# A three-stage transformer block on one core: the first stage's loads and order rebuilt, and the first expert block's weights split during the last narrowing

## What was changed

In the first stage, all eight groups of rows have a buffer of their own and are requested at the start (`rows_in`), with the constants that are needed late behind them. The query, key and value weights pass through `lt`, requested once the second group has landed; W1 and W2 are loaded into the buffers of late row groups and split later, between the pieces of the routing work on GpSimd, in pieces of 512 columns. The first window is split straight from `xt` in SBUF (`split_first_window`), with no trip through DRAM. VectorE takes one of the two copies of each turned group, ScalarE keeps the other. TensorE's order of the lead is interleaved: queries, keys, and the turns of groups 5 to 7, with the first scores ahead of the second gate product; copies of groups 4 to 7 wait for `xw_split`. ScalarE runs a Sqrt and an Exp on dummy data ahead of use.

At the third stage, the split of block 0's gate and up weights is issued between the last sums of the dense part, the turn of its rows stands between narrow products 1 and 2, biases and down weights are requested after the last wide product, and `wait_dense_done` moves behind these.

```diff
-LEAD = ["Q0", "Q1", "K0", "K1", "K2", "K3"] + V + ["BO"]
+LEAD = ["Q0", "Q1", "K0", "K1", "K2", "K3", "V0", "V1", "BO", "V2", "V3", "V4"]
...
-SMALL = 9
+SMALL, LATE = 3, 6
...
-        wraw = tile("wraw", [2, KC * F1])
-        xg = tile("xg", [XB, GT, D])
         lt = tile("lt", [2, GN])
+        xg_a = tile("xg_a", [GH, GT, D])
+        xg_b = tile("xg_b", [GH, GT, D])
...
+        gs, hf = (tile(n, [4, BT]) for n in ("gs", "hf"))
+        gu_s = [tile(n, [2, GUW], F32R) for n in ("gu_s1", "gu_s0")][::-1]
         dw_s = tile("dw_s", [2, 2, DWW], F32R)
+        xt_h, xt_l = (tile(n, [2, KC, BT], F32R) for n in ("xt_h", "xt_l"))
...
-            eng.wait_ge(wraw_split, len(DENSE))
+
+        def rows_in(g):
+
+            return (xg_a if g < GH else xg_b)[:, g % GH]
+
+        def raw_dense(n):
+
+            if n < 3:
+                return lt[:, n % 2, :]
+            return xg_b[:, 2 * (n - 3):2 * (n - 2)].rearrange("p g t d -> p (g t d)")
+
+        def wait_copied(eng, groups):
+
+            for copied in xt_copied:
+                eng.wait_ge(copied, groups)
         @block.sync
         def _(sp):
-            for g in range(XB):
-                sp.dma_start(xg[:, g], x_g[g]).then_inc(xg_loaded[g], 16)
...
+            def load_rows(g):
+                sp.dma_start(rows_in(g), x_g[g]).then_inc(xg_loaded[g], 16)
...
+            def load_late():
+                sp.dma_start(masks[:, :, :].rearrange("p n c -> p (n c)"), const[:, C_W:C_ALL]).then_inc(late_loaded, 16)
+                sp.dma_start(wo_s[:, :, :], wo.rearrange("(c p) n -> p c n", p=P)).then_inc(late_loaded, 16)
+                for n in range(4):
+                    sp.dma_start(rowb[:, n, :], rows[n:n + 1, :].to_broadcast([P, D])).then_inc(late_loaded, 16)
+
+            def load_small():
+                sp.wait_ge(gate_zero, 1)
+                sp.dma_start(gate_s[:, :, 0:E], gate).then_inc(small_loaded, 16)
+                sp.dma_start(gb_b[:, :], rows[4:5, 0:E].to_broadcast([P, E])).then_inc(small_loaded, 16)
+                sp.dma_start(col[:, :], cols).then_inc(small_loaded, 16)
...
             def store_xt(g):
-                sp.wait_ge(xt_copied, g * KC + KC)
+                wait_copied(sp, g + 1)
                 sp.dma_start(xt_dram[:, :, WIN + g * GN:WIN + (g + 1) * GN], xt[:, g % GH]).then_inc(xt_stored[g % GH], 16)
-            def load_again(g):
-
-                sp.wait_ge(xn_ready, g * GT + GT)
-                sp.dma_start(xg[:, g % XB], x_g[g + XB]).then_inc(xg_loaded[g % XB], 16)
...
-            for g in range(XB):
-                load_again(g)
+            load_rows(0)
+            sp.dma_start(cst[:, :], const[:, 0:C_W]).then_inc(const_loaded, 16)
+            for g in range(1, GH):
+                load_rows(g)
+            load_small()
+            for g in range(GH, NG):
+                load_rows(g)
+            load_late()
+            for g in range(GH + 1):
                 store_xt(g)
-            sp.wait_ge(pads_filled, 32)
-            for g in range(2):
+            for g in range(3):
                 sp.wait_ge(xt_stored[g], 16)
-            load_group(0)
-            for g in range(XB, NG):
+            load_group(1)
+            for g in range(GH + 1, NG):
                 store_xt(g)
-            sp.wait_ge(xt_stored[2], 16)
-            sp.wait_ge(xw_split, 1)
-            load_group(1)
+            fill_pad()
             for n in range(FILLS):
                 fill(n)
             wait_first_done(sp)
             load_residual(0)
+            sp.wait_ge(pads_filled, 16)
...
-            wait_dense_done(sp)
-            store_out(NG - 1)
+            b, n = m_use(f"F{FC1 - 1}", CLOSING)
+            sp.wait_ge(m_full[b], n + 1)
             load_bias(0, 0, False)
             load_bias(1, 1, False)
             load_dw(0, 0, False)
+            load_dw(1, 1, False)
+            wait_dense_done(sp)
+            store_out(NG - 1)
             load_gu(2, 0)
-            load_dw(1, 1, False)
...
             def load_dense(n):
                 src, _, chunks, width = DENSE[n]
-                if n >= 2:
-                    pool.wait_ge(wraw_split, n - 1)
-                pool.dma_start(wraw[:, n % 2, 0:chunks * width].rearrange("p (c n) -> p c n", c=chunks),
-                               src.rearrange("(c p) n -> p c n", p=P)).then_inc(wraw_loaded[n % 2], 16)
+                if n == 2:
+                    pool.wait_ge(wraw_split, 1)
+                if n >= 3:
+                    pool.wait_ge(xn_ready, (GH + 2 * (n - 2)) * GT)
+                pool.dma_start(raw_dense(n).rearrange("p (c n) -> p c n", c=chunks),
+                               src.rearrange("(c p) n -> p c n", p=P)).then_inc(wraw_loaded[n], 16)
             nc.gpsimd.memset(gate_s[:, :, :], 0.0).then_inc(gate_zero, 1)
-            load_dense(0)
...
             def split_window(g, cs):
-                pool.wait_ge(win_loaded, g * 16 + 16)
+                pool.wait_ge(win_loaded, g * 16)
...
-            for n, (_, dst, chunks, width) in enumerate(DENSE):
-                if n + 1 < len(DENSE):
-                    load_dense(n + 1)
-                else:
-                    split_window(0, slice(0, WN))
-                pool.wait_ge(wraw_loaded[n % 2], 16 * (n // 2 + 1))
-                w = wraw[:, n % 2, 0:chunks * width]
+            def split_first_window():
+                pool.wait_ge(zrec_ready, 2)
+                for part in (xw_h, xw_l):
+                    nc.gpsimd.tensor_copy(part[:, :, 0:WIN], zrec[:, 0:KC * WIN].rearrange("p (k s) -> p k s", k=KC)).then_inc(xw_zero, 1)
+                for g, to, of in ((0, slice(WIN, WIN + GN), slice(0, GN)), (1, slice(WIN + GN, WN), slice(0, WIN))):
+                    wait_copied(pool, g + 1)
+                    for k in range(KC):
+                        nc.gpsimd.tensor_copy(xw_h[:, k, to], xt[:, g, k, of]).then_inc(first_hi, 1)
+                    pool.wait_ge(first_hi, g * KC + KC)
+                    for k in range(KC):
+                        ins = nc.gpsimd.tensor_tensor(xw_l[:, k, to], xt[:, g, k, of], xw_h[:, k, to].bitcast(F32), ALU.subtract)
+                pool.wait_ge(xw_zero, 2)
+                ins.then_inc(xw_split, 1)
+                nc.gpsimd.sem_inc(xw_hi, 1)
+
+            def split_dense(n):
+                _, dst, chunks, width = DENSE[n]
+                pool.wait_ge(wraw_loaded[n], 16)
+                w = raw_dense(n)
                 hi, lo = (dst[:, part].rearrange("p c n -> p (c n)") for part in range(2))
-                nc.gpsimd.tensor_copy(hi, w).then_inc(wraw_hi, 1)
+                pieces = [slice(at, at + GN) for at in range(0, chunks * width, GN)]
+                for cs in pieces:
+                    ins = nc.gpsimd.tensor_copy(hi[:, cs], w[:, cs])
+                ins.then_inc(wraw_hi, 1)
                 pool.wait_ge(wraw_hi, n + 1)
-                nc.gpsimd.tensor_tensor(lo, w, hi.bitcast(F32), ALU.subtract).then_inc(wraw_split, 1)
+                for cs in pieces:
+                    ins = nc.gpsimd.tensor_tensor(lo[:, cs], w[:, cs], hi[:, cs].bitcast(F32), ALU.subtract)
+                ins.then_inc(wraw_split, 1)
+            pool.wait_ge(xg_loaded[1], 16)
+            load_dense(0)
+            load_dense(1)
+            split_dense(0)
+            load_dense(2)
+            split_dense(1)
+            split_dense(2)
+            split_first_window()
+            load_dense(3)
+            load_dense(4)
...
+            pool.wait_ge(late_loaded, 16 * LATE)
             add_bias(0)
+            split_dense(3)
...
             assert done[0] == ROUTE_SLOTS
+            split_dense(4)
...
             def copy_group(g):
                 act.wait_ge(xt_full, g + 1)
                 if g >= GH:
                     act.wait_ge(gate_full, 1)
+                    act.wait_ge(xw_split, 1)
                     act.wait_ge(xt_stored[g % GH], 16)
-                for k in range(KC):
-                    nc.scalar.activation(xt[:, g % GH, k, :], bank[2 * (g % 2) + k][:, :], ACT.Copy).then_inc(xt_copied, 1)
+                nc.scalar.activation(xt[:, g % GH, 0, :], bank[2 * (g % 2)][:, :], ACT.Copy).then_inc(xt_copied[0], 1)
...
-            act.wait_ge(const_loaded, 16)
-            sqrt_group(0)
-            for g in range(NG):
-                if g + 1 < NG:
-                    sqrt_group(g + 1)
-                normalise_group(g)
-                if g >= 1:
-                    copy_group(g - 1)
-                if g == GH + 2:
-                    copy_logits(0)
-            copy_group(NG - 1)
-            copy_logits(1)
...
-            act.wait_ge(small_loaded, 16 * SMALL)
-            nc.scalar.activation(nbq[:, :], col[:, 0:KC], ACT.Copy, scale=-SCALE).then_inc(nbq_ready, 1)
-            act.wait_ge(nbq_ready, 1)
-            for c in range(KC):
-                q_copy(LEADING, c)
-            for j in range(WT):
-                v_copy(LEADING, j)
+            act.wait_ge(sd_warm, 1)
```

(187 more changed lines are left out.)

13 lines of the change are left out of this document (4 added, 9 removed).

## The program it belongs to

```python
xn = layernorm(x)                                  # x: 1 x 4096 x 256, f32
# attention block on xn: 8 heads of 32, window 64, each query sees |i - j| <= 64
q, k, v = xn @ Wq + bq, xn @ Wk + bk, xn @ Wv + bv
a = softmax(mask(q @ k.T * scale)) @ v
t = layernorm(xn + a @ Wo + bo) * gamma + beta
attn = t + gelu(t @ W1 + b1) @ W2 + b2             # W1: 256 x 1024
# 8 experts, each token uses its best two, F = 816
w, idx = top2(softmax(xn @ gate_w.T + gate_b))     # weights normalised
moe = sum over the two of w * (silu((xn @ gp_w.T + gp_b) * (xn @ up_w.T + up_b)) @ down_w.T + down_b)
out = x + attn + moe
```

## The kernel as it stood

| what | value |
|---|---|
| time, median of 3 (lowest to highest) | 1128.77 us (1127.62 to 1131.9) |
| the profiled execution, its own time | 1132.38 us |
| its span | 1130.3 us |
| mean granted TensorE clock | 0.971 |
| TensorE matmuls busy | 1041.0 us (92%) |
| VectorE / ScalarE / GpSimd busy | 832.5 / 833.1 / 746.8 us |
| DMA bytes | 98.36 MB |

### Profiler output for the unedited kernel

One profiled execution on the slowest core, in us unless ns is written; L12 is line 12 of the kernel. 1 busy time (PEld: TensorE's weight loads), 2 busy tenths in 40 slices (PEclk: granted clock), 3 DMA queues, 4 the chain that ended last, 5 costly groups with the idle time before them and its releaser, 6 DMA issues.

```text
span 1130.3 us, 29452 instructions
## 1 busy us (share of the span) xinstructions
PE 1041.0 (92%) x8776; PEld 960.2 (85%) x8776; DVE 832.5 (74%) x1930; ACT 833.1 (74%) x1988; POOL 746.8 (66%) x1037
## 2 busy tenths in 40 slices
PE   1778989999999999988899999999999999999994
PEld 1556868787878787868899999999999999999993
DVE  4278566666666666665788888888888888888871
ACT  3665768686868686864788888887878887888781
POOL 5325656363636363522578888887888888888885
PEclk8789999999999999999899999999999999999998
DMA  9692011120201010411621222234621263125520
GB/s 314 225 314 71 25 58 60 43 63 34 65 33 65 33 42 33 167 57 52 233 57 28 37 37 37 37 95 133 212 63 29 37 181 69 31 37 157 163 49 2
DMA packets 62773, 98.36 MB, mean 87 GB/s; under 512 B 9425, under 2 KB 52433, under 8 KB 61073
## 3 DMA queue, kind: packets, MB, share of 16 engines
q1 hardware_dynamic: 47648, 78.16, 21.8%
q0 software_dynamic: 15088, 19.75, 9.3%
HBM read 130.13 MB, written 37.50 MB: 148 GB/s over the span
## 4 chain that ended last, share of the span: by engine, by line
PE 53%; ACT 9%; issue 8%; DVE 7%; POOL 7%; DMA 4%; POOLq 1%; DVEq 0%; ACTq 0%
PE bank L1279 14%; PE bank L1281 14%; PE bank L1280 14%; POOL ht L641 4%; DMA out_dram<-ys,dest 3%; DVE sm L1045 3%; PE bank L1379 2%; ACT sm L754 2%; PE bank L1417 2%; PE bank L1389 2%; PE bank L1410 2%; POOL out_dram L653 1%; PE bank L1576 1%; PE bank L1610 1%; DVE wide_share L1054 1%
## 5 line engine op out<-in xcount | busy, mean ns | idle before, releaser
L1279 PE MATMUL bank<-xt_h,gu_s 128*128 128x256 f32 (+1 forms) x1014 | 290.4, 286 | 7.7 <-DVE hf L1215 5.8
L641 POOL TENSOR_TENSOR ht<-hf,ht 128x256 fp32r<-128x256 f32 (+1 forms) x273 | 248.4, 919 | 60.9 <-ACT ht L858 50.1
L1280 PE MATMUL bank<-xt_l,gu_s 128*128 128x256 f32 (+1 forms) x1014 | 287.0, 283 | 0.0
L1281 PE MATMUL bank<-xt_h,gu_s 128*128 128x256 f32 (+1 forms) x1014 | 286.5, 283 | 0.0
L1202 DVE TENSOR_TENSOR gu_s<-raw_gu,gu_s 128x512 fp32r<-128x512 f32 (+1 forms) x273 | 199.9, 755 | 2.7 <-ACT gu_s L865 2.5
L1279 PEld LDWEIGHTS bank<-xt_h,gu_s 128*128 128x128 f32 (+1 forms) x1014 | 192.0, 189 | 9.3 <-issue 6.9
L1281 PEld LDWEIGHTS bank<-xt_h,gu_s 128*128 128x128 f32 (+1 forms) x1014 | 191.8, 189 | 0.0
L1280 PEld LDWEIGHTS bank<-xt_l,gu_s 128*128 128x128 f32 (+1 forms) x1014 | 191.3, 189 | 0.0
L847 ACT ACTIVATE gs<-bank,bias 128x256 f32<-128x256 f32 x234 | 110.2, 471 | 86.1 <-PE bank L1281 80.3
L653 POOL DMA_INDIRECT out_dram<-ys,dest x78 | 128.0, 1640 | 54.4 <-POOL ht L641 30.7
L754 ACT ACTIVATE sm<-sm,least 128x256 f32<-128x256 f32 x256 | 126.9, 500 | 26.6 <-DVE least L1045 26.5
(11 more groups left out here) (183 smaller groups left out, 2700.2 us busy)
## 6 DMA issues: line engine op xcount, KB each, us to landing
raw_gu<-in_gu_dram SPq DMA_DIRECT2D x39, 1648.0 KB
raw_dw<-in_dw_dram SPq DMA_DIRECT2D x39, 768.0 KB
xs_dram<-zrec SPq DMA_DIRECT2D x6, 1677.0 KB, 18.3
xr<-xs_dram SPq DMA_DIRECT2D x39, 258.0 KB, 2.8
xwin<-xt_dram SPq DMA_DIRECT2D x8, 640.0 KB, 4.2
raw_dw<-in_dw_dram SPq DMA_DIRECT2D x78, 64.0 KB
xg<-in_x_dram SPq DMA_DIRECT2D x8, 512.0 KB, 8.8
xt_dram<-xt SPq DMA_DIRECT2D x8, 512.0 KB, 3.6
```

The lines of the kernel that those rows point to most:

```text
L641: nc.gpsimd.tensor_tensor(low, hf[0:m, ring(c), :], ht[0:m, p, 0, c, :].bitcast(F32), ALU.subtract).then_inc(h_split, 1)
L1279: nc.tensor.matmul(dst, lhs[0], rhs[0], start=start, stop=False)
L1280: nc.tensor.matmul(dst, lhs[0], rhs[1], start=False, stop=False)
L1281: return nc.tensor.matmul(dst, lhs[1], rhs[0], start=False, stop=stop)
```

## Timing with the edit

Change in run time: -1.1%.

The changed kernel takes 1116.28 us (median of 4, 1113.68 to 1118.78); the kernel before took 1130.34 us in the same comparison (median of 4). The ratio is 0.9887, with a 95% interval of 0.9865 to 0.991: faster by 1.13%, which is 12.8 us by the ratio and 14.1 us by the medians. The profiled execution took 1116.63 us, its span is 1114.8 us and its mean granted TensorE clock 0.977, where the span before was 1130.3 us and the clock 0.971.

The account below looks back on a forecast made before the run. TensorE, busy 92% of the span, was taken to be starved at both ends of the change and to bound the blocks behind. First stage 9 + third stage 7 = 16 us off 1128.8, written as 1112.5 us; range 1104 to 1122.

Parts of the forecast that it names:

- The first stage's times: First stage: wq and wk land near 15 us, wv near 23, window split and queries near 30, first turn at 55.
- forecast gain of 11 us at the first turn: First stage: the query moves by 20 us, shrinking to about 11 at the first turn: 55 instead of 66 us.
- W1's split out of the path: First stage: the change takes W1's split, with the DRAM trip, out of the path to the first query; no separate size.
- the step that failed: Opening turn: W2's split, about 7.5 us where GpSimd waited 5.3, delays the scatter some 2 us; first stage nets 9 us.
- the way to a slower time: First stage gains nothing, late scatter and splits slowing VectorE push first turns 12 us, third stage gains 5: 1136 us; no chance given.
- 6 us from the splits under the narrow products: Third stage's start: with block 0 split before, first gate and up product comes near 531 instead of 537.0 us: 6 us.
- 1 us from down weights already there: Third stage: about 1 us more gained from down weights that are already there.

## Review

### Why the time fell, and where the prediction was right and wrong

**Main cause.** The kernel is faster because two stretches in which TensorE was starved became shorter. At the start, the projections of the first window waited before for a trip of the window through DRAM (its split ended at 44.8 us) and, last of all, for the turns of all row groups and the second gate product (until 50.3 us). The first query moves from 50.3 to 31.4 us and the first turn from 66.0 to 53.8 us: TensorE is busy 34.0 us of the first 66 before and 34.4 us of the first 53 after. About 8 us of the 12.2 are left at the end of the eight turns (gelu's last table load at 497.1 us instead of 505.3). At the start of the expert stage, VectorE splits the first expert's weights while TensorE still runs the last narrow products: the first product of gate and up follows 2.2 us after the last dense sum instead of 8.6. With the expert part alone undone the kernel took 1121.84 us against 1116.28 (ratios to the kernel before 0.9931 and 0.9887), so that part is worth 5 to 6 us, within wide intervals, and the first stage the other 7.8 us.

**The first stage's times.** The forecast let wq and wk land near 15 us, wv near 23 us, the window's split end near 30 us and the first turn start at 55 us. Measured were 15.4, 24.15, 31.3 and 53.8 us. The forecast gain of 11 us at the first turn was 12.2. What bounds the query now is the chain of weights on GpSimd: wv's transfer, its split, the window's split. Requesting all eight row groups at once, the most visible part of the change, shows no gain: with groups 4 to 7 requested as before the kernel took 1114.14 us (0.9869, interval 0.9827 to 0.991), and wv landed 3.6 us earlier. With the window read back from DRAM the kernel took 1120.62 us, 4.4 us more by the ratios; with TensorE's old order, 1120.06 us, 3.0 us more. Each of these two is a part of the gain, and neither is the whole: at the first turn they give back 3.4 and 2.4 us of the 12.2. They were not undone together, and what the other 6 us are owed to is not shown by a run. The timelines show where they may come from: the rows are normalised sooner. ScalarE normalised group 0 at 12.32 us before, behind Sqrt's table load and behind the statistics of group 1, whose rows VectorE awaited; after the change it did so at 7.10 us.

```profile
12.32 2.07 ACT L694 ACTIVATE xn<-xg,shift,rstd 128x256 f32<-128x256 f32 x4
```

```profile
7.10 2.07 ACT L743 ACTIVATE xn<-xg_a,shift,rstd 128x256 f32<-128x256 f32 x4 [0.52 <-DVE shift L971]
```

The forecast also took W1's split out of the path before, and there it was right in a way that it did not say. On GpSimd itself W1's split was not what the window waited for: it ended at 27.8 us, and GpSimd then idled 12.8 us for the window, whose read from DRAM was requested only at 34.5 us, behind the stores of groups 0 to 3 in the queue of SyncE.

```profile
34.51 0.39 SPq L385 DMA_DIRECT2D xwin<-xt_dram  x1
```

```profile
40.56 1.25 POOL L517 CAST xw_h<-xwin 128x1280 fp32r<-128x1280 f32 x1 [12.77 <-DMA xwin<-xt_dram]
```

But the store of group 3 stood in that queue, and group 3 could not be normalised before VectorE had its shift. That instruction, on 4 columns, lasted 3.61 us instead of 0.16, until GpSimd's subtract of W1 (2048 columns, 23.30 to 27.79 us) ended, and ScalarE normalised the group right behind it:

```profile
23.30 4.49 POOL L531 TENSOR_TENSOR w_s<-wraw,w_s 128x2048 fp32r<-128x2048 f32 x1
```

```profile
24.19 3.61 DVE L915 SCALAR_TENSOR_TENSOR shift<-mv,rstd 128x4 f32<-128x4 f32 x1
```

```profile
27.84 2.08 ACT L694 ACTIVATE xn<-xg,shift,rstd 128x256 f32<-128x256 f32 x4 [3.41 <-DVE shift L915]
```

So W1's split held the chain to the window by about 3.4 us, through VectorE. No run took it alone out of the kernel before.

**What was given back: the step that failed.** The forecast let the first stage's gain shrink by 2 us, because W2's split (7.5 us) stands between the slots and the first scatter, where 5.3 us were free. W1's split in the opening turn had no term in the sum; that the splits slow VectorE stood only in the way to a slower time. Measured, the 12.2 us at the first turn were 9.3 us at the first sum of the slots and 6.4 us at the first scatter and at the first gelu. The second loss, 2.9 us, is the one that was forecast: W2's split took 7.6 us and held GpSimd until 93.9 us, and VectorE's last write of the routing weights, for which the scatter waits too, ended at 94.0 us. The first loss, also 2.9 us, is the missing term. What had grown was VectorE's own work beside both splits. Its second routing pick took 8.0 us beside W1's split instead of 3.9, with single instructions of 1.42 us instead of 0.42, and the last writes of the routing weights took 4.4 us beside W2's instead of 0.8. From the first turn to the first sum of the slots it took 17.4 us before and 20.4 us after, but 16.2 us with W1's split moved ahead of the turn; from there to the first scatter 17.4 us before and 20.2 us after, but 17.6 us with both splits left out. The time from the first turn to gelu was 47.5 us before and 53.4 us after; with W1's split ahead it was 49.1 us and the kernel took 1111.40 us; with both left out it was 45.8 us and 1107.84 us. GpSimd's waiting time in the turn was taken for free time, without asking what VectorE does in it. The 3.61 us of the shift on 4 columns, above, had stood in the profile before as a hint.

The Trainium skill, on the page "SBUF — State Buffer", section "SBUF: two separate sides", says that VectorE and GpSimd share one pair of ports as an exclusive lock, needed by a VectorE instruction in a 2-port mode or, against a GpSimd instruction that reads SBUF, by one with two inputs in SBUF, and that whoever comes first keeps it for its whole instruction. The traces agree: beside the splits instructions with two SBUF inputs last 0.7 to 1.42 us and the reduces 0.42 us. Copies and casts with one SBUF input grew too, a copy on 32 columns from 0.18 to 0.75 us and two casts from 0.40 to 2.40 us together; in which mode these ran no run here shows.

**The third stage.** Forecast were 6 us from the splits under the narrow products and 1 us from down weights already there. The first product came 14.3 us earlier in a trace in which the last dense sum was 7.9 us earlier: 6.4 us, as forecast. With this part alone undone, 5.6 us were lost by the medians and 5.0 by the ratios, so the 1 us for the down weights is not seen, nor is it excluded within these intervals.

**The sum.** Forecast were 16 us, which from 1128.8 us gives 1112.8 and not the 1112.5 us written down; measured was 1116.28 us, a gain of 12.8 us by the ratio (10.2 to 15.3 by its interval), 14.1 us by the medians and 15.5 us by the two spans. For the first stage 9 us were forecast, and 8.3 us were left at the last turn. That these are so close is in part luck: the gain at the first turn was 1.2 us larger than forecast, and what was given back by the last turn was 3.9 us instead of 2, so two errors offset each other. The third stage's start gave 6.4 of the 7 us. The way to a slower time, a first stage held up by its weights together with splits that slow VectorE, was real in its second half but its first half did not happen: the window's split ended at 31.3 us.

### What to carry to other kernels

An idle stretch of GpSimd is free for an elementwise split only if VectorE has in it neither an instruction with two SBUF inputs nor a copy or cast from SBUF to SBUF, as far as these runs show: look at the other engine's timeline before moving work there. When a first stage is rebuilt, look for the last arrival on the chain to the first matmul that matters (here one small weight and its split) before giving buffers and queue places to bulk loads. Splitting the next stage's weights between the last sums of the stage before cost 0.4 us here (from gelu's last table load to the last sum 23.5 us instead of 23.1), because VectorE had waited 2.4 us for each of those sums, and the gain lasts when TensorE bounds the stage behind.

### What the runs showed of the hardware

TensorE's granted clock during the first queries differed between executions with nearly equal starts, by what TensorE had done just before. After idle times of 4.35, 4.15 and 3.36 us ahead of the first query, the clock in the stretch from 30 to 36 us was 0.50, 0.52 and 0.72; after 1.25 us, and after no recorded idle time, it was 1.00. After 6.99 us, with the window read back from DRAM, it was 0.50 in the stretch from 36 to 40 us. The idle times of 4.35, 4.15, 3.36 and 1.25 us belong to kernels whose programs are the same up to the window's split, so which level the queries get can change from one execution to the next; with the rows requested as before, the gate product came later and closed the gap. The price here was 2.5 us for twelve matmuls (5.3 against 2.8 us), which is as much as the measured worth of the new order of TensorE at the first turn. It was not foreseen. The Trainium skill, on the page "TensorE: Matmul & The Clock Gate", part 1, says that the engine's default is the throttled level, 1.2 GHz, and that activity releases it, to 2.4 GHz; the granted clocks of 0.50 and 1.00 agree with these two levels.

VectorE's instructions beside a GpSimd split last up to several times as long, and in 512-column pieces the hold on each is shorter than in one: 3.61 us for one instruction beside a subtract of 2048 columns in one piece, at most 1.42 us beside pieces of 512 columns, for which the subtract took 5.0 to 5.5 us in all instead of 4.5.
